# The lists that give every engine's order of work are laid out anew: cross attention and a 4-bit feed-forward layer on one core

## What was changed

No operation is added, taken away or altered, apart from the `warm` matmuls: there were 51 of them and there are 55, at other places of the first iterations. What changes is the order of the calls in the lists of all five engines and of the transfers: in iterations -1 to 2, in iterations 31 to 34, and in the `else` list, that is in the loop itself. Which call closes one iteration and which opens the next moves with it, so the short lists of iterations 1, 2 and 31 differ too. `T_ORDER`, the loop's order of the transposes, stays; `T_EDGE`, the order at the edges, is altered in a few places. In VectorE's list for the last batches `scale_a` moves ahead of `o_times(-3)`. ScalarE's and GpSimd's lists, of which nothing is shown, are reordered in the same way.

```diff
--- before.py
+++ after.py
...
@@ -367,28 +367,28 @@
...
                 else:
-                    rn_store(-2); rn_load(-2); xs_store(-2); xs_load(-2); ld_ct(1); ld_xa(1); ss_store(-1)
-                    store(-3); ld_bias(-2); ss_load(-1); ld_c(2); ld_xr(-1)
+                    rn_store(-2); rn_load(-2); xs_store(-2); xs_load(-2); ld_xa(1); store(-3); ld_ct(1)
+                    ss_store(-1); ld_bias(-2); ss_load(-1); ld_xr(-1); ld_c(2)
...
@@ -567,66 +567,65 @@
...
                 elif isinstance(t, int) and t == 0:
                     warm(4, 0); k_log(0, 0); warm(6, 0); k_log(1, 0); turn_k(0, 0, 0); turn_k(0, 1, 0)
-                    spread_scale(1); products(); k_log(2, 0); spread_scale(2); warm(4, 0); q_log(0, 0)
-                    q_log(1, 0); turn_k(1, 0, 0); turn_k(1, 1, 0); warm(8, 0); k_log(3, 0); q_log(2, 0)
-                    spread_scale(3); turn_k(2, 0, 0); m_part(0, 0, 0); m_part(0, 1, 0); turn_k(2, 1, 0)
-                    m_part(0, 2, 0); m_part(0, 3, 0); spread_scale(4); q_log(3, 0); turn_k(3, 0, 0)
-                    turn_k(3, 1, 0); q_log(4, 0); warm(5, 1); m_part(1, 0, 0); turn_q(0, 0); turn_q(1, 0)
-                    m_part(1, 1, 0); spread_scale(5); m_part(1, 2, 0); m_part(1, 3, 0); q_log(5, 0); a_part(0)
-                    k_log(0, 1); spread_scale(6); warm(5, 0); k_log(1, 1); turn_k(0, 0, 1); turn_k(0, 1, 1)
-                    q_log(6, 0); q_log(7, 0); warm(3, 0); turn_k(1, 0, 1); turn_q(2, 0); k_log(2, 1)
-                    turn_k(1, 1, 1); warm(4, 0); m_part(0, 0, 1); turn_q(3, 0); m_part(0, 1, 1)
...
+                    spread_scale(1); products(); k_log(2, 0); warm(3, 0); q_log(0, 0); spread_scale(2)
+                    turn_k(1, 0, 0); turn_k(1, 1, 0); q_log(1, 0); q_log(2, 0); warm(3, 0); k_log(3, 0)
+                    warm(3, 0); m_part(0, 0, 0); spread_scale(3); m_part(0, 1, 0); turn_k(2, 0, 0)
+                    m_part(0, 2, 0); turn_k(2, 1, 0); m_part(0, 3, 0); q_log(3, 0); turn_k(3, 0, 0)
+                    spread_scale(4); turn_k(3, 1, 0); q_log(4, 0); warm(6, 1); m_part(1, 0, 0)
+                    m_part(1, 1, 0); m_part(1, 2, 0); m_part(1, 3, 0); spread_scale(5); a_part(0)
+                    turn_q(0, 0); q_log(5, 0); k_log(0, 1); turn_q(1, 0); warm(8, 0); turn_k(0, 0, 1)
+                    k_log(1, 1); turn_k(0, 1, 1); q_log(6, 0); q_log(7, 0); spread_scale(6); warm(2, 0)
+                    turn_k(1, 0, 1); turn_q(2, 0); k_log(2, 1); turn_k(1, 1, 1); warm(8, 0); k_log(3, 1)
...
                 elif isinstance(t, int) and t == B:
-                    out_half(1, -2); a_part(-1); q_log(4, -1); turn_q(0, -1); turn_q(1, -1); q_log(5, -1)
-                    q_log(6, -1); turn_q(2, -1); q_log(7, -1); ffn(0, -3); ffn(1, -3); ffn(2, -3)
-                    turn_q(3, -1); ffn(3, -3); ffn(4, -3); ffn(5, -3); ffn(6, -3); turn_q(4, -1); ffn(7, -3)
-                    ffn(8, -3); turn_q(5, -1); turn_q(6, -1); ffn(9, -3); ffn(10, -3); out_half(0, -1)
-                    turn_q(7, -1); ffn(11, -3); ffn(12, -3); ffn(13, -3); ffn(14, -3); squares_last(0, -1)
...
+                    out_half(1, -2); a_part(-1); q_log(4, -1); q_log(5, -1); turn_q(1, -1); ffn(0, -3)
+                    q_log(6, -1); q_log(7, -1); turn_q(2, -1); ffn(1, -3); ffn(2, -3); ffn(3, -3); ffn(4, -3)
+                    turn_q(3, -1); ffn(5, -3); turn_q(4, -1); ffn(6, -3); ffn(7, -3); ffn(8, -3); ffn(9, -3)
+                    ffn(10, -3); out_half(0, -1); ffn(11, -3); turn_q(5, -1); turn_q(6, -1); ffn(12, -3)
+                    ffn(13, -3); ffn(14, -3); turn_q(7, -1); squares_last(0, -1); ffn(15, -3); out_half(1, -1)
...
                 else:
-                    m_part(1, 3, 0); q_log(4, 0); turn_q(0, 0); out_half(1, -1); a_part(0); q_log(5, 0)
-                    turn_q(1, 0); k_log(0, 1); q_log(6, 0); ffn(0, -2); ffn(1, -2); turn_q(2, 0); ffn(2, -2)
-                    k_log(1, 1); ffn(3, -2); ffn(4, -2); ffn(5, -2); turn_k(0, 0, 1); turn_k(0, 1, 1)
-                    ffn(6, -2); ffn(7, -2); q_log(7, 0); turn_q(3, 0); turn_k(1, 0, 1); k_log(2, 1)
-                    turn_k(1, 1, 1); ffn(8, -2); turn_q(4, 0); ffn(9, -2); m_part(0, 0, 1); ffn(10, -2)
-                    m_part(0, 1, 1); m_part(0, 2, 1); k_log(3, 1); m_part(0, 3, 1); turn_k(2, 0, 1)
-                    turn_k(2, 1, 1); ffn(11, -2); ffn(12, -2); ffn(13, -2); turn_q(5, 0); ffn(14, -2)
-                    ffn(15, -2); turn_k(3, 0, 1); q_log(0, 1); q_log(1, 1); turn_k(3, 1, 1); out_half(0, 0)
-                    turn_q(6, 0); q_log(2, 1); turn_q(7, 0); m_part(1, 0, 1); m_part(1, 1, 1); q_log(3, 1)
-                    m_part(1, 2, 1)
+                    m_part(1, 3, 0); turn_q(0, 0); q_log(4, 0); out_half(1, -1); a_part(0); q_log(5, 0)
+                    turn_q(1, 0); k_log(0, 1); ffn(0, -2); turn_q(2, 0); ffn(1, -2); ffn(2, -2); ffn(3, -2)
+                    q_log(6, 0); ffn(4, -2); k_log(1, 1); ffn(5, -2); turn_k(0, 0, 1); turn_k(0, 1, 1)
+                    ffn(6, -2); q_log(7, 0); ffn(7, -2); turn_q(3, 0); turn_k(1, 0, 1); k_log(2, 1)
+                    turn_k(1, 1, 1); ffn(8, -2); turn_q(4, 0); ffn(9, -2); m_part(0, 0, 1); m_part(0, 1, 1)
+                    ffn(10, -2); m_part(0, 2, 1); m_part(0, 3, 1); k_log(3, 1); turn_k(2, 0, 1); ffn(11, -2)
+                    ffn(12, -2); turn_k(2, 1, 1); ffn(13, -2); turn_q(5, 0); q_log(0, 1); ffn(14, -2)
+                    ffn(15, -2); turn_k(3, 0, 1); turn_k(3, 1, 1); q_log(1, 1); out_half(0, 0); q_log(2, 1)
+                    turn_q(6, 0); turn_q(7, 0); m_part(1, 0, 1); m_part(1, 1, 1); m_part(1, 2, 1); q_log(3, 1)
...
@@ -1010,80 +1009,80 @@
...
                 elif isinstance(t, int) and t == B + 1:
-                    q_total(6, -2); lo_q(2, -2); q_max_of(7, -2); q_less(7, -2); q_recip(6, -2); o_times(-3)
-                    scale_a(-2); finish(0, -4); q_total(7, -2); stats2(-3); mean2(-3); lo_q(3, -2)
-                    lo_q(4, -2); q_recip(7, -2); blocks_x(-3); stats2(-2); lo_q(5, -2); lo_q(6, -2)
...
+                    q_total(4, -2); q_recip(4, -2); q_total(5, -2); q_recip(5, -2); lo_q(2, -2); scale_a(-2)
+                    q_max_of(7, -2); q_less(6, -2); q_less(7, -2); o_times(-3); lo_q(3, -2); finish(0, -4)
+                    q_total(6, -2); q_total(7, -2); stats2(-3); mean2(-3); q_recip(6, -2); lo_q(4, -2)
...
                 else:
-                    mean2(-2); q_total(7, -1); q_recip(7, -1); lo_q(5, -1); q_max_of(0, 0); q_less(0, 0)
-                    lo_k(3, 0, 0); lo_k(3, 1, 0); blocks_x(-2); q_max_of(1, 0); q_less(1, 0); lo_q(6, -1)
-                    q_max_of(2, 0); q_total(0, 0); q_less(2, 0); q_recip(0, 0); lo_q(7, -1); q_max_of(3, 0)
-                    q_total(1, 0); finish(1, -3); q_max_of(4, 0); lo_q(0, 0); k_recip(0); q_less(3, 0)
-                    q_total(2, 0); q_less(4, 0); q_recip(1, 0); q_recip(2, 0); scale_a(0); q_total(3, 0)
-                    q_total(4, 0); k_max(0, 1); q_recip(3, 0); q_max_of(5, 0); lo_q(1, 0); stats1(1)
-                    q_max_of(6, 0); q_less(5, 0); mean1(1); q_recip(4, 0); k_max(1, 1); lo_q(2, 0)
-                    ss_floor(-1); lo_k(0, 0, 1); lo_k(0, 1, 1); q_less(6, 0); finish(0, -2); q_total(5, 0)
-                    lo_q(3, 0); lo_k(1, 0, 1); lo_k(1, 1, 1); k_max(2, 1); q_recip(5, 0); q_max_of(7, 0)
-                    o_times(-1); q_total(6, 0); q_less(7, 0); lo_q(4, 0); q_recip(6, 0); k_max(3, 1)
-                    lo_k(2, 0, 1); lo_k(2, 1, 1); stats2(-1)
+                    q_max_of(0, 0); mean2(-2); lo_q(5, -1); k_recip(0); q_total(7, -1); q_recip(7, -1)
+                    q_less(0, 0); lo_k(3, 0, 0); blocks_x(-2); q_max_of(1, 0); lo_k(3, 1, 0); q_less(1, 0)
+                    q_max_of(2, 0); q_total(0, 0); q_recip(0, 0); q_less(2, 0); lo_q(6, -1); lo_q(7, -1)
+                    q_max_of(3, 0); q_less(3, 0); q_total(1, 0); q_recip(1, 0); q_max_of(4, 0); q_total(2, 0)
+                    finish(1, -3); q_less(4, 0); q_recip(2, 0); lo_q(0, 0); scale_a(0); q_max_of(5, 0)
+                    lo_q(1, 0); q_less(5, 0); q_total(3, 0); q_recip(3, 0); k_max(0, 1); lo_q(2, 0); stats1(1)
+                    q_max_of(6, 0); ss_floor(-1); q_total(4, 0); k_max(1, 1); mean1(1); lo_k(0, 0, 1)
+                    q_recip(4, 0); q_less(6, 0); lo_k(0, 1, 1); finish(0, -2); lo_q(3, 0); q_total(5, 0)
+                    lo_k(1, 0, 1); lo_k(1, 1, 1); q_max_of(7, 0); k_max(2, 1); lo_q(4, 0); o_times(-1)
+                    q_recip(5, 0); q_total(6, 0); q_recip(6, 0); k_max(3, 1); lo_k(2, 0, 1); q_less(7, 0)
+                    stats2(-1); lo_k(2, 1, 1)
...
```

More of the change, by code:

```diff
@@ L45 @@
         ("qT", 5, 1), ("kT", 6, 2), ("kT", 7, 2), ("qT", 6, 1), ("qT", 7, 1), ("qT", 0, 2), ("qT", 1, 2),
[2 rows of a table removed]
[2 rows of a table added]
     1: (
[1 row of a table removed]
+),
     2: (
@@ L52 @@
     B - 1: (
-),
+        ("qT", 0, 0),),
     B: (
-        ("qT", 0, -1), ("qT", 1, -1), ("qT", 2, -1), ("qT", 3, -1), ("qT", 4, -1), ("qT", 5, -1),
```

(139 more changed lines are left out.)

145 lines of the change are left out of this document (28 added, 117 removed), and 7 rows, old and new, of the table T_EDGE.

## The program it belongs to

```python
def attn(q, k, v):                                   # k = v = ctx
    qh, kh, vh = (einsum('bcn,oc->bon', a, W).reshape(b, 8, 64, -1) for a, W in ((q,Wq),(k,Wk),(v,Wv)))
    qh = softmax(qh, axis=-2) * 64 ** -0.5
    kh = softmax(kh, axis=-1)
    context = einsum('bhdn,bhen->bhde', kh, vh)
    out = einsum('bhde,bhdn->bhen', context, qh).reshape(b, 512, -1)
    out = einsum('bcn,oc->bon', out, Wo) + bo[None, :, None]
    norm = maximum(sqrt(sum(out * out, axis=1, keepdims=True)), 1e-12)
    return out / norm * g * sqrt(128)
x = x + attn(layernorm(x), ctx, ctx)
x = x + einsum('bsi,oi->bso', layernorm(x), dequantize_4bit(weight_q4, weight_scale)) + bias
```

## Where the time went without the edit

| | before |
|---|---|
| time, median of 3 | 1448.23 us (1447.91 to 1451.94) |
| the profiled execution's own time | 1445.88 us |
| its span in the profile | 1444.2 us |
| TensorE matmuls busy | 1408.2 us, 98% |
| TensorE weight loads busy (they overlap the matmuls) | 1161.9 us, 80% |
| VectorE busy | 1271.9 us, 88% |
| ScalarE busy | 924.4 us, 64% |
| GpSimd busy | 925.8 us, 64% |
| granted TensorE clock, mean | 0.998 of full |
| DMA | 153.44 MB, 106 GB/s |

### One profiled run, no edit

One profiled execution on the slowest core, in us unless ns is written; L12 is line 12 of the kernel. 1 busy time (PEld: TensorE's weight loads), 2 busy tenths in 40 slices (PEclk: granted clock), 3 DMA queues, 4 the chain that ended last, 5 costly groups with the idle time before them and its releaser, 6 DMA issues.

```text
span 1444.2 us, 27227 instructions
## 1 busy us (share of the span) xinstructions
PE 1408.2 (98%) x8358; PEld 1161.9 (80%) x8358; DVE 1271.9 (88%) x2130; ACT 924.4 (64%) x1597; POOL 925.8 (64%) x852
## 2 busy tenths in 40 slices
PE   8989999999999999999999999999999999999988
PEld 6767788888888887888888888888888888888866
DVE  7998889998989898989999989899989999988962
ACT  6766666666676666676666676766666766666632
POOL 4766657666656766666766666766666766665742
PEclk9999999999999999999999999999999999999999
DMA  4214333344332344332344333344333334433322
GB/s 135 74 60 117 100 88 91 117 131 128 105 96 79 116 131 129 103 102 76 113 131 131 103 102 85 108 127 131 114 100 83 106 122 131 117 110 83 110 71 94
DMA packets 235666, 153.44 MB, mean 106 GB/s; under 512 B 144092, under 2 KB 209752, under 8 KB 235640
## 3 DMA queue, kind: packets, MB, share of 16 engines
q1 hardware_dynamic: 235640, 153.12, 36.3%
HBM read 119.80 MB, written 33.28 MB: 106 GB/s over the span
## 4 chain that ended last, share of the span: by engine, by line
PE 63%; DVE 20%; issue 10%; DMA 3%; ACT 3%; SPq 1%; POOL 0%; DVEq 0%; ACTq 0%; POOLq 0%
PE tb L411 10%; PE ob L240 7%; PE ob L242 7%; PE ob L241 7%; PE yb L240 4%; PE yb L241 4%; PE yb L242 4%; PE ql L240 3%; DVE qT_lo L867 3%; PE kl L240 3%; DVE qs L849 3%; PE ql L241 3%; PE ql L242 3%; PE kl L242 2%; PE kl L241 2%
## 5 line engine op out<-in xcount | busy, mean ns | idle before, releaser
L1107 POOL TENSOR_TENSOR qs<-qs,q_rz 128x512 f32<-128x512 f32 x256 | 266.7, 1047 | 320.8 <-DVE q_rz L861 320.5
L666 ACT CAST kT_hi<-tb 128x512 fp32r<-128x512 f32 x256 | 147.4, 590 | 168.6 <-PE tb L411 166.5
L240 PE MATMUL yb<-wT_hi,xT_hi 128*128 128x512 f32 x504 | 215.0, 427 | 2.1 <-DVE x1b L972 1.4
L856 DVE TENSOR_REDUCE q_rz<-qs 128x8 f32<-128x512 f32 x256 | 170.4, 676 | 46.3 <-ACT qs L650 46.3
L879 DVE TENSOR_TENSOR kT_lo<-tb,kT_hi 128x512 fp32r<-128x512 f32 x256 | 172.4, 684 | 40.5 <-ACT kT_hi L666 37.8
L242 PE MATMUL yb<-wT_hi,xT_lo 128*128 128x512 f32 x504 | 199.1, 395 | 0.0
L241 PE MATMUL yb<-wT_lo,xT_hi 128*128 128x512 f32 x504 | 198.9, 395 | 0.0
L867 DVE TENSOR_TENSOR qT_lo<-tb,qT_hi 128x512 fp32r<-128x512 f32 x256 | 172.6, 675 | 17.8 <-ACT qT_hi L644 17.8
L650 ACT ACTIVATE qs<-qs 128x512 f32<-128x512 f32 x256 | 159.9, 636 | 33.4 <-DVE qs L849 33.4
L849 DVE TENSOR_TENSOR qs<-ql,q_max 128x512 f32<-128x512 f32 x256 | 173.8, 680 | 4.4
L644 ACT CAST qT_hi<-tb 128x512 fp32r<-128x512 f32 x256 | 150.0, 587 | 41.5 <-PE tb L411 41.4
(11 more groups left out here) (128 smaller groups left out, 3565.0 us busy)
## 6 DMA issues: line engine op xcount, KB each, us to landing
cx<-in_ctx_dram SPq DMA_DIRECT2D x32, 512.0 KB, 4.2
xa<-in_x_dram SPq DMA_DIRECT2D x32, 512.0 KB, 4.7
cx<-in_ctx_t_dram SPq DMA_DIRECT2D x32, 512.0 KB, 4.1
...
```

The lines of the kernel that those rows point to most:

```text
L240: pe.matmul(dst, w_hi, m_hi, start=start, stop=False)
L856: nc.vector.tensor_reduce(q_rz[:, i % 4, :], heads(qs[:, i % 4, :]), AX_X, ALU.add).then_inc(q_sum_done, 1)
L1107: nc.gpsimd.tensor_tensor(v, v, q_rz[:, i % 4, :].unsqueeze(2).to_broadcast([P, HEADS, DH]), ALU.mult).then_inc(q_scaled, 1)
```

## Expected

The prediction took TensorE to bound the loop and VectorE the start. Its terms, -1 (loop) - 1 + 0.5 (start) - 3 (end) = -4.5 us, took 1448.2 to 1443.7 us, range 1435 to 1451.5 us.

## Measured

Change in run time: -0.94%.

| | before | after |
|---|---|---|
| time, median of 4 runs | 1448.07 us (1447.41 to 1451.94) | 1435.89 us (1432.96 to 1436.45) |
| ratio | | 0.9906, 95% interval 0.9884 to 0.9928 |
| the profiled execution's time, its span | 1445.88, 1444.2 us | 1436.45, 1434.7 us |

The change made the kernel 12.2 us faster by the medians.

A forecast was written before the change was run, and what follows sets the result against it.

The forecast's parts named there:

- The loop: In the loop's 28 passes, about 1 us of TensorE's 5.5 us of named waits for the transposed queries goes.
- The end: From 1380 to 1400 us, scaling the last batch's attention matrix before the wait saves 3 of TensorE's 6.0 us idle.
- The start: From 60 to 100 us, 1 us of VectorE's 2.16 us gap is won; four more constant products cost at most 0.5 us.
- The rival: In the loop, TensorE waits 0.3 us more in each of 28 passes, 8.4 us: about 1453 us; chance of slower 0.17.

## Review

### Why the prediction had the direction right and the size wrong

**The main cause.** The change is faster mainly because VectorE's loop list starts the block transpose of the layer norm's result (`blocks_x`) ahead of one split of the transposed keys (`lo_k(3, 1)`) instead of behind it. With that one swap alone in the kernel before, the time fell from 1449.15 to 1437.03 us, a ratio of 0.9915 with an interval of 0.9899 to 0.9931; the whole change has 0.9906. The new loop lists as a whole, without the others, have 0.9936 (0.9912 to 0.9960): the rest of the loop's moves add nothing to this one that can be seen. With that one place put back in the kernel after, the time rose from about 1436 to 1466.65 us. The chain is in the traces: the transfer that `blocks_x` starts lands in time, ScalarE's wait for it falls from 6.7 to 0.6 us over the loop, what stands behind it in ScalarE's order comes earlier (the copy that frees the PSUM bank of the key logits, then the exponentials), VectorE waits 34.4 - 26.1 = 8.3 us less for these with the swap alone, and TensorE's stalls at two PSUM banks shrink, from 0.18 to 0.02 us and from 0.38 to 0.14 us a pass. The same move also fills a wait of VectorE ahead of `lo_k(3, 1)`, of 0.16 us in the kernel before and of 0.6 us in the kernel after, where the new order of the transposes would open it; how the 12 us of the swap and the 30 us of putting it back divide between the late transfer and this wait was not measured apart.

**The loop: 1 us forecast, 8.3 us measured.** This is the term that was mis-sized. The prediction took matmuls that are busy 198.93 of 200 us, and named waits of 5.5 us in 1160 us, as the bound on what an order can win in the loop; 2.0 us more stood in the same view, TensorE's waits for ScalarE's copy of the column sums, at one of the two places where the gain lay. The step fails because a matmul's record lasts 0.40 us while the next starts after 0.23 us: a stall of up to 0.17 us hides in the overlap, and of a longer one that much is missing. Timed from start to start, TensorE lost 0.18 us ahead of `k_log(0, 1)` and 0.38 us ahead of `turn_k(1, 1, 1)` in each pass of 43.06 us, about 14.5 us in 26 passes, while the gaps of the busy time in 220 to 1320 us add up to 1100 - 1093.43 = 6.6 us. The pass after takes 42.74 us, and (43.06 - 42.74) x 26 = 8.3 us. The same 1100 us, before, after, and with the earlier `blocks_x` alone in the kernel before (after the stretch and its length: matmuls, weight loads, VectorE, ScalarE, GpSimd, each as busy us and instructions):

```profile
220.00:1320.00 1100.00, 1093.43 (x6539) 909.29 (x6537) 999.51 (x1662) 724.07 (x1254) 730.49 (x669) 1.00 0.38 109
```

```profile
220.00:1320.00 1100.00, 1096.51 (x6585) 919.12 (x6584) 1012.88 (x1673) 742.14 (x1263) 715.60 (x671) 1.00 0.39 109
```

```profile
220.00:1320.00 1100.00, 1099.63 (x6598) 917.43 (x6597) 1000.35 (x1677) 731.09 (x1264) 735.88 (x673) 1.00 0.38 110
```

Before to after, the matmuls' busy time rose by 0.3% and the weight loads' by 1.1%, for 0.7% more instructions in the same time: the idle time shows 3.1 of the 8.3 us. With `blocks_x` alone the matmuls are busy 1099.63 of 1100 us, and still 0.16 us a pass is lost. The Trainium skill (Perfetto Trace Analysis, section Identifying the Most-Contended Engine) says that the busy share of matmuls is no good measure of how near TensorE is to its limit, and to use the share of its peak rate that the matmuls reach and the busy share of the weight loads instead. The traces agree on the first: 99% before the change, while the loop still had 0.7% to give by order alone. On the second they decide nothing: the weight loads went from 83 to 84%, and the kernel with the fastest pass of all, 42.66 us with `blocks_x` alone, spends slightly less time on them, 917.43 us, than the kernel after with its 42.74 us, 919.12 us.

**The end: 3 us forecast, 1.7 us measured.** The prediction held that the gap of 6.0 us from 1380 to 1400 us would close by half when the scaling of the last batch's attention matrix no longer stands behind the wait for a transfer. That gap shrank to 2.05 us, but a new one of 3.0 us opened from 1360 to 1380 us, where the chain now runs through the store and load of the column sums, 2.20 and 1.60 us, and the granted clock falls near the end as it did before. One wait for a transfer was traded for another, and from 1340 us to the end the idle time fell only from 12.5 to 10.8 us. The lists outside the loop alone, old loop kept, took 1447.91 against 1449.46 us, 0.9993 with an interval of 0.9978 to 1.0008: no gain that can be measured.

**The start: 0.5 us to win, 0.5 us lost in the traces.** TensorE's idle time from 80 to 100 us fell from 3.86 to 2.98 us, as forecast, but it was busy 6.60 instead of 8.00 us in the first 10 us, and the granted clock was 0.83 of full from 10 to 20 us, 0.92 from 30 to 40 and 0.87 from 40 to 60, where it had been 1.00 throughout. So part of the start ran at the lower of the clock's two levels, 1.2 GHz. That is not shown to come from the change: over the first 213 us its mean was 0.98 in the kernel after, and also in the kernel before with a single call moved in VectorE's loop list (`lo_q(3)`, or `blocks_x`), which has the old start lists and reaches the fourth column sums of TensorE's order at 216.11 and 215.68 us, later than the 213.96 us of the kernel after. What the new start is worth stays open.

**The rival.** The prediction's way to a slower time was a loop in which VectorE's order makes TensorE wait 0.3 us more a pass, for about 8 us. It did not happen here, but a loss of that size was a true danger, by another engine's list: putting ScalarE's copy of the column sums ahead of the split of the feed-forward input cost 8.0 us (1457.50 against 1449.46 us), since ScalarE then waited 0.3 us in nearly every pass.

**What is not needed.** Moving the split of the third block of queries (`lo_q(3)`) ahead of a row sum, alone in the kernel before, gained 7.3 us (1442.12 against 1449.46 us); undone in the kernel after it cost nothing (1434.82 us). Both swaps act on the same stall, the one ahead of `turn_k(1, 1, 1)`, so their gains must not be added. Which other moves of the new lists make the second one needless was not tried.
